# Layer 0 of a three-layer cross-interaction tower: fp32 matmuls or three single-pass matmuls of split products, with a new order of steps

**Profile.** The page is one execution under the profiler, slowest core; times in us unless marked ns, Lnnn a source line. Parts: engine busy times, 40 slices in busy tenths (PEclk is TensorE's granted clock), DMA queues, the critical chain, the costliest instruction groups (busy, mean ns, idle before and its releaser), DMA issues.

```text
span 217.2 us, 3274 instructions; the slowest of 8 cores (212.6 to 217.2 us)
## 1 busy us (share of the span) xinstructions
PE 198.4 (91%) x930; PEld 154.1 (71%) x930; DVE 142.8 (66%) x468; ACT 122.3 (56%) x436; POOL 118.9 (55%) x124
## 2 busy tenths in 40 slices
PE   8784986989989998999899989998999899999995
PEld 8773754767766776677667767776776677877994
DVE  3222679577767786768676967596759676978001
ACT  2203472845875587658665866575657566893002
POOL 3781580582898389838983781358135723673000
PEclk9996597999999999999999999999999999999999
DMA  5487111001796101100110000000000000000000
GB/s 104 100 274 204 13 25 21 3 3 9 199 289 257 11 16 10 22 3 2 10 18 6 1 7 15 2 3 0 2 0 0 0 3 2 2 0 0 3 0 0
DMA packets 9295, 8.89 MB, mean 41 GB/s; under 512 B 6673, under 2 KB 8004, under 8 KB 9150
## 3 DMA queue, kind: packets, MB, share of 16 engines
q1 hardware_dynamic: 7422, 8.19, 13.2%
q0 software_dynamic: 1280, 0.32, 1.8%
q10 hardware_dynamic: 576, 0.19, 0.6%
HBM read 8.41 MB, written 0.28 MB: 40 GB/s over the span
## 4 chain that ended last, share of the span: by engine, by line
PE 65%; DVE 13%; ACT 7%; issue 6%; another core or an unknown queue 5%; DMA 2%; DVEq 0%; ACTq 0%
PE x_ps L594 12%; PE y_ps L618 12%; PE y_ps L624 12%; PE y_ps L621 11%; DVE acc L520 10%; PE spread_ps L576 6%; ACT scaled L391 4%; PE y_ps L682 4%; PE g_ps L634 3%; DMA place_u<-in_place 2%; ACT diag L397 2%; DVE products L479 2%; DVE x_twice L469 1%; PE g_ps L586 1%
## 5 line engine op out<-in xcount | busy, mean ns | idle before, releaser
L520 DVE SCALAR_TENSOR_TENSOR acc<-y_ps,x_t,acc 128x128 f32<-128x128 f32 x320 | 86.8, 342 | 12.9 <-PE y_ps L624 11.6
L391 ACT ACTIVATE scaled<-y_ps,x_t 128x128 f32<-128x128 f32 x240 | 69.3, 374 | 39.1 <-PE y_ps L624 33.4
L618 PE MATMUL y_ps<-w_hi,x_hi 128*128 128x512 f32 (+1 forms) x160 | 72.6, 454 | 0.8 <-issue 0.8
L319 POOL TENSOR_TENSOR scaled<-scaled 128x512 f32<-128x512 f32 x32 | 41.2, 1287 | 56.7 <-ACT scaled L391 54.7
L624 PE MATMUL y_ps<-w_hi,x_lo 128*128 128x512 f32 (+1 forms) x160 | 63.6, 398 | 0.0
L621 PE MATMUL y_ps<-w_lo,x_hi 128*128 128x512 f32 (+1 forms) x160 | 62.8, 393 | 0.0
L288 POOL DMA_INDIRECT got<-in_tables,row_of x40 | 39.4, 986 | 18.3 <-issue 8.2
L397 ACT ACTIVATE diag<-x_t,consts 128x39 f32<-128x39 f32 x128 | 38.9, 392 | 0.0
L618 PEld LDWEIGHTS y_ps<-w_hi,x_hi 128*128 128x128 f32 x160 | 30.5, 191 | 9.5 <-ACT x_hi L383 2.1
L624 PEld LDWEIGHTS y_ps<-w_hi,x_lo 128*128 128x128 f32 x160 | 30.4, 190 | 8.2 <-DVE x_lo L484 1.6
L621 PEld LDWEIGHTS y_ps<-w_lo,x_hi 128*128 128x128 f32 x160 | 30.7, 192 | 5.9
(11 more groups left out here) (75 smaller groups left out, 130.6 us busy)
## 6 DMA issues: line engine op xcount, KB each, us to landing
w_sb<-in_w SPq DMA_DIRECT2D x1, 2496.0 KB
g_sb<-in_w SPq DMA_DIRECT2D x4, 512.0 KB, 8.9
wt_sb<-in_wt SPq DMA_DIRECT2D x1, 768.0 KB
got<-in_tables,row_of POOLq DMA_INDIRECT x40
x_sb<-x_rows SPq DMA_DIRECT2D x14, 39.0 KB
wt_sb<-in_wt SPq DMA_DIRECT2D x1, 512.0 KB
g_sb<-in_w SPq DMA_DIRECT2D x1, 448.0 KB
x_rows<-got SPq DMA_DIRECT2D x28, 8.0 KB, 1.8
```

The costliest lines, as they stand in the source:

```text
L319: nc.gpsimd.tensor_tensor(total, total, scaled[:, k, n, :], ALU.add).then_inc(pool_step, 1)
L391: end = nc.scalar.activation(scaled[:, k, i, m * H:(m + 1) * H], y_ps[:, (NBANK * g + n) % YRING, m * H:(m + 1) * H], ACT.Copy, scale=x0_t ...
L520: nc.vector.scalar_tensor_tensor(into, y_ps[:, (NBANK * g + n) % YRING, m * H:(m + 1) * H], x0_t[:, g, j:j + 1], first if i == 0 else into ...
L618: mm(out, hi, w1_hi[:, cols], start=True, stop=False)
```

**Timings so far.**

| | us |
|---|---|
| median of 3 runs (lowest to highest) | 224.81 (220.22 to 225.70) |
| the profiled execution, its own time | 219.33 |
| its span on the slowest core | 217.2 |
| busy in it: TensorE, VectorE, ScalarE, GpSimd | 198.4, 142.8, 122.3, 118.9 |

**Reference program.**

```python
e = jnp.stack([tbl_f[ids[:, f]] for f in range(39)], axis=1)      # (1024, 39, 16)
def _cin_layer(X0, Xi, W, b):                                      # H = 128
    Wr = W.reshape(H, F0_, Fi)
    return jnp.einsum('hjk,bjd,bkd->bhd', Wr, X0, Xi) + b[None, :, None]
Xi = X0
for W, b in Ws:                                                    # W0, W1, W2
    Xi = _cin_layer(X0, Xi, W, b)
    res.append(Xi.sum(axis=2))
z = jnp.concatenate(res, axis=1)
h = jnp.maximum(jnp.concatenate([z, dense_ctx], axis=1) @ W_top1 + b_top1, 0.0)
h = jnp.maximum(h @ W_top2 + b_top2, 0.0)
y = h @ W_top3
```

**Patch.** From the third pair on, layer 0 takes three single-pass matmuls for each tile (high x high, low x high, high x low) in place of one fp32 matmul. For this ScalarE rounds `w0_sb` once and the products of each pair in four pieces, and VectorE subtracts to get the low parts, once and in four pieces as well. The steps come from two tables, one for the second pair and one for the later ones; the high and low parts of `x0` are made up to a pair earlier. The first two of the five loads of W1 are issued ahead of the wait for the first gathers. The second pair's gathers have a semaphore each, and each is stored when it has landed. The filler matmuls between the first gathers go from 3 to 1.

```diff
+W1_FIRST = 2
...
 JB = N // H
...
-WARM_FIRST, WARM_GATHER, WARM_LAST = 26, 3, 2
+WARM_FIRST, WARM_GATHER, WARM_LAST = 26, 1, 2
...
-SPREAD_AT = {4: (0,), 9: (1,), 13: (2,), 16: (3,)}
-MULTIPLY_AT = {7: (0,), 11: (1,), 14: (2,), 15: (3,)}
-LAYER0_AT = {9: (0,), 13: (1, 2), 16: (3, 4), 18: (5, 6)}
-X0_HI_AT, X0_LO_AT, LEFT_AT, X1_HI_AT, X1_LO_AT = {0: (0,)}, {1: (0,)}, {6: (0,)}, {16: (0,)}, {18: (0,)}
+SPLIT = 2
...
+class Steps:
...
+    def __init__(self, spread, left, multiply, hi, lo, layer0, x0_hi, x0_lo, x1_hi, x1_lo):
...
+FIRST = Steps({7: (0,), 10: (1,), 13: (2,), 16: (3,)}, {6: (0,)}, {8: (0,), 11: (1,), 14: (2,), 15: (3,)}, {}, {},
+              {10: (0,), 13: (1, 2), 16: (3, 4), 18: (5, 6)}, {3: (1,), 19: (2,)}, {5: (1,), 18: (2,)}, {16: (0,)}, {18: (0,)})
+LATER = Steps({2: (0,), 6: (1,), 9: (2,), 11: (3,)}, {3: (0,)}, {4: (0,), 7: (1,), 8: (2,), 12: (3,)},
+              {6: (0,), 9: (1,), 10: (2,), 13: (3,)}, {7: (0,), 11: (1,), 12: (2,), 14: (3,)},
+              {9: (0,), 13: (1, 2), 14: (3, 4), 17: (5, 6)}, {16: (2,)}, {17: (2,)}, {16: (0,)}, {18: (0,)})
...
+def steps(g):
+    return FIRST if g < 2 else LATER
...
 def due(entries, g, banks, n):
...
         x0_sb = sb("x0_sb", [TWICE, NP, PAIR])
-        x0_twice = sb("x0_twice", [TWICE, NP, PAIR], fp32r)
+        x0_twice = sb("x0_twice", [TWICE, KEEP, PAIR], fp32r)
...
         w0_sb = sb("w0_sb", [P0, NT0, H])
+        w0_hi = sb("w0_hi", [P0, NT0, H], fp32r)
+        w0_lo = sb("w0_lo", [P0, NT0, H], fp32r)
         w1_hi = sb("w1_hi", [H, F * H], fp32r)
...
         products = sb("products", [P0, NT0, PAIR])
+        products_hi = sb("products_hi", [P0, NT0, PAIR], fp32r)
+        products_lo = sb("products_lo", [P0, NT0, PAIR], fp32r)
...
         first_gathered = [sem(f"first_gathered{i}") for i in range(NB)]
-        gathered = [None] + [sem(f"gathered{u}") for u in range(1, NP)]
+        second_gathered = [sem(f"second_gathered{i}") for i in range(NB)]
+        gathered = [None, None] + [sem(f"gathered{u}") for u in range(2, NP)]
...
-            for i in range(NB):
-                sp.wait_ge(first_gathered[i], 16)
             for k in range(NBANK // 2):
+                if k == W1_FIRST:
...
+                    for i in range(NB):
+                        sp.wait_ge(first_gathered[i], 16)
                 cols = slice(cols_of(2 * k).start, cols_of(2 * k + 1).stop)
...
-                sp.wait_ge(gathered[u], 16 * NB)
+                if u > 1:
+                    sp.wait_ge(gathered[u], 16 * NB)
                 for i in range(NB):
+                    if u == 1:
+                        sp.wait_ge(second_gathered[i], 16)
                     sp.dma_start(bass.AP(x0_rows, (F * u + FB * i) * PAIR, [[D, PS], [PAIR, FIELDS[i]], [1, D]]),
...
                 sp.wait_ge(stored[u], 16 * NB)
...
             def gather(u, i):
-                done = first_gathered[i] if u == 0 else gathered[u]
+                done = (first_gathered, second_gathered)[u][i] if u < 2 else gathered[u]
                 pool.indirect_dma_start(
...
                     in_offset=bass.IndirectOffsetOnAxis(ap=row_of[0:PS * FIELDS[i], NB * u + i:NB * u + i + 1], axis=0),
...
                 act.wait_ge(x0_loaded[q], 32)
-                nc.scalar.activation(x0_twice[:, q, :], x0_sb[:, q, :], ACT.Copy).then_inc(x0_hi_made, 1)
+                if q >= KEEP:
+                    act.wait_ge(spread_done, NS * (q - KEEP + 1))
+                nc.scalar.activation(x0_twice[:, q % KEEP, :], x0_sb[:, q, :], ACT.Copy).then_inc(x0_hi_made, 1)
...
+            def split_w0_hi():
+                act.wait_ge(w0_folded, 1)
+                nc.scalar.activation(w0_hi[:, :, :], w0_sb[:, :, :], ACT.Copy).then_inc(w0_hi_made, 1)
...
+            def split_products_hi(q, c):
+                ts = SPREADS[c]
+                act.wait_ge(products_made, NS * q + c + 1)
+                if q > SPLIT:
+                    act.wait_ge(products_used, NT0 * (q - 1) + ts[-1] + 1)
+                nc.scalar.activation(products_hi[:, ts[0]:ts[-1] + 1, :], products[:, ts[0]:ts[-1] + 1, :], ACT.Copy).then_inc(products_hi_made, 1)
...
                 act.wait_ge(spread_done, NS * q + 1)
...
                     keep_x1_hi(0)
+            split_w0_hi()
             act.wait_ge(x0_t_kept, 1)
...
                         keep_x0_t(turns(g))
-                    if q is not None and due(X0_HI_AT, g, act_banks(g), n):
-                        keep_x0_hi(q)
                     make_diag(g, range(2 * i, 2 * i + 2))
-                    if q is not None and due(LEFT_AT, g, act_banks(g), n):
-                        keep_left(q)
-                    if q is not None and due(X1_HI_AT, g, act_banks(g), n):
-                        keep_x1_hi(q)
+                    if q is not None:
+                        if due(steps(g).left, g, act_banks(g), n):
+                            keep_left(q)
+                        for c in due(steps(g).hi, g, act_banks(g), n):
+                            split_products_hi(q, c)
+                        for ahead in due(steps(g).x0_hi, g, act_banks(g), n):
+                            if g // 2 + ahead < NP:
+                                keep_x0_hi(g // 2 + ahead)
+                        if due(steps(g).x1_hi, g, act_banks(g), n):
+                            keep_x1_hi(q)
...
                 dve.wait_ge(x0_hi_made, q + 1)
-                nc.vector.tensor_tensor(x0_twice[LOW:TWICE, q, :], x0_sb[LOW:TWICE, q, :], x0_twice[LOW:TWICE, q, :].bitcast(fp32),
+                nc.vector.tensor_tensor(x0_twice[LOW:TWICE, q % KEEP, :], x0_sb[LOW:TWICE, q, :], x0_twice[LOW:TWICE, q % KEEP, :].bitcast(fp32),
                                         ALU.subtract).then_inc(x0_lo_made, 1)
...
             def multiply(q, c):
...
                 dve.wait_ge(spread_done, NS * q + c + 1)
-                if q > 0:
+                if 0 < q <= SPLIT:
                     dve.wait_ge(products_used, NT0 * (q - 1) + ts[-1] + 1)
...
+            def split_w0_lo():
+                dve.wait_ge(w0_hi_made, 1)
+                nc.vector.tensor_tensor(w0_lo[:, :, :], w0_sb[:, :, :], w0_hi[:, :, :].bitcast(fp32), ALU.subtract).then_inc(w0_lo_made, 1)
...
+            def split_products_lo(q, c):
+                ts = slice(SPREADS[c][0], SPREADS[c][-1] + 1)
+                dve.wait_ge(products_hi_made, NS * (q - SPLIT) + c + 1)
+                nc.vector.tensor_tensor(products_lo[:, ts, :], products[:, ts, :], products_hi[:, ts, :].bitcast(fp32),
+                                        ALU.subtract).then_inc(products_lo_made, 1)
...
                 dve.wait_ge(x1_hi_made, q + 1)
...
                 split_w1_lo(n)
+            split_w0_lo()
...
                     if q is not None:
-                        if due(X0_LO_AT, g, dve_banks(g), n):
-                            keep_x0_lo(q)
-                        for c in due(MULTIPLY_AT, g, dve_banks(g), n):
+                        for c in due(steps(g).multiply, g, dve_banks(g), n):
                             multiply(q, c)
-                        if due(X1_LO_AT, g, dve_banks(g), n):
+                        for c in due(steps(g).lo, g, dve_banks(g), n):
+                            split_products_lo(q, c)
+                        for ahead in due(steps(g).x0_lo, g, dve_banks(g), n):
+                            if g // 2 + ahead < NP:
+                                keep_x0_lo(g // 2 + ahead)
+                        if due(steps(g).x1_lo, g, dve_banks(g), n):
                             keep_x1_lo(q)
...
                 for k in range(2):
-                    end = mm(spread_to(q, c)[:, k, :], spread[:, 2 * c + k, :], x0_twice[:, q, :], start=True, stop=True)
+                    end = mm(spread_to(q, c)[:, k, :], spread[:, 2 * c + k, :], x0_twice[:, q % KEEP, :], start=True, stop=True)
                 end.then_inc(spread_done, 1)
...
                     pe.wait_ge(x1_summed, q)
-                pe.wait_ge(products_made, NS * q + (t + 1) // 2 + 1)
-                mm(x1_ps[:, 0:PAIR], w0_sb[:, t, :], products[:, t, :], start=t == 0, stop=t == NT0 - 1).then_inc(products_used, 1)
+                c = (t + 1) // 2
+                if q < SPLIT:
+                    pe.wait_ge(products_made, NS * q + c + 1)
+                    mm(x1_ps[:, 0:PAIR], w0_sb[:, t, :], products[:, t, :], start=t == 0, stop=t == NT0 - 1).then_inc(products_used, 1)
+                    return
+                if q == SPLIT and t == 0:
+                    pe.wait_ge(w0_lo_made, 1)
+                pe.wait_ge(products_hi_made, NS * (q - SPLIT) + c + 1)
+                mm(x1_ps[:, 0:PAIR], w0_hi[:, t, :], products_hi[:, t, :], start=t == 0, stop=False)
+                mm(x1_ps[:, 0:PAIR], w0_lo[:, t, :], products_hi[:, t, :], start=False, stop=False)
+                pe.wait_ge(products_lo_made, NS * (q - SPLIT) + c + 1)
+                mm(x1_ps[:, 0:PAIR], w0_hi[:, t, :], products_lo[:, t, :], start=False, stop=t == NT0 - 1).then_inc(products_used, 1)
...
```

(19 more changed lines are left out.)

**Effect.** The edit cost 5.7% of the run time.

The changed kernel is slower: median 231.94 us of 4 runs (231.85 to 232.21), against 222.51 us of 4 (218.67 to 225.70) for the kernel before; the ratio is 1.057, with a 95% interval of 1.041 to 1.074. The profiled execution took 232.21 us, its slowest core 229.6 us (before: 219.33 and 217.2).

A forecast was written before the change was run, and what follows sets the result against it. TensorE was taken to bound the kernel from 40 to 200 us. The terms summed to 7.8 - 3 + 2 = 6.8 us gained, 218 from the median of 224.8, stated as 216.5 us since the next median may lie lower; range 210 to 223.

The forecast's parts named there:

- The single-pass matmuls save 42 x 0.07 = 2.9 us: Layer 0 on TensorE, seven tiles, six pairs: three single-pass matmuls take 0.36 us against 0.43 in fp32, saving 2.9 us.
- The new steps take 0.52 and 0.30 us of waits off each of six pairs, 4.9 us: TensorE's waits for the low part of x0 (0.52 us) and high part of x1 (0.30) go, saving 4.9 us.
- VectorE gets 2.2 us more a pair, and 3 us of the gains go back in waits: VectorE's subtractions take it from 16.0 to 18.2 us of a pair; waits at the five-bank ring return 3 of 7.8 us.
- The start gains 2 us: At the start, storing gather by gather and spreading later halve TensorE's loss; less 1 us for splitting W0, 2 us gained.
- The strongest way to the other side: VectorE becomes the pace, 226 us: Every spread waits for VectorE's multiplication, 0.6 us four times a pair, giving 226 us; chance of slower 0.10.

**Why the prediction was wrong.**

The prediction was 216.5 us with a range of 210 to 223, faster by 3%. The kernel took 231.9 us in the median; beside the kernel before it is 5.7% slower.

**The main cause.** The change makes the low part of x0 for the pair after next just ahead of the low part of x1 on VectorE, and layer 1 of the next pair cannot go on without the latter. At the first change of pair the piece of x0 itself waits 2.01 us, since the new table puts the high part that it is made from one step later on ScalarE, and TensorE stands still for 2.90 us. On five of the eight cores the granted clock then falls to 0.50 for a while, which costs up to 2.6 us more (the second pair takes 24.16 us on three cores, 25.6 to 26.8 on the others, 21.43 before). At each of the next five changes TensorE waits 1.3 us, and 0.55 us at the last (9.9 us in all seven; the kernel before has no such wait of its matmuls). With the low part of x1 made first on VectorE and the piece of x0 behind it, the second pair took 21.5 to 21.6 us on six of the eight cores (the other two had a lower clock throughout, 22.3 us) and a later one 22.04 in place of 22.80. Put alone into the kernel before, the new place of the two parts of x0 made it 1.53% slower (1.06 to 2.00%), and its second pair took 25.35 us on core 0.

The Trainium skill (PSUM — Partial Sum Buffer, Engine vs sequencer instructions) says that the queues of ScalarE, VectorE and GpSimd are strict FIFO. The trace agrees: nothing on VectorE overtook the piece that waited 2.01 us.

Of the 12.4 us that the slowest core lost (217.2 to 229.6), that exchange gives back 26.81 - 21.54 = 5.3 in the second pair and 113.51 - 109.90 = 3.6 in the five after it, 8.9 us in all. The split as it was placed is 3.3 us more (core 0 took 169.0 us from the second x1 to the end with the split and 165.7 with layer 0 in fp32, both with the low part of x1 first). The new steps are 0.8 us (164.9 in the kernel before), and the start gave 0.4. These four are read on different cores, so their sum of 12.6 is good to some 0.2 us.

**The split costs by its place.** With the order mended, a pair took 22.04 us with the split and 21.52 us with layer 0 in fp32. With four tiles of layer 0 one step later on TensorE it took 21.39 us with the split.

The steps of the prediction, one by one:

- *The single-pass matmuls save 42 x 0.07 = 2.9 us.* Right as a cost of TensorE: with their waits taken out (the third matmul reading the high products, no subtraction) a pair took 21.00 us, 0.52 less than in fp32, and 7 x 0.07 is 0.49. The Trainium skill (FP8 and Floating Point Precision, TensorE Precision Notes) counts four passes for true fp32, where the split takes three. The trace agrees roughly: a tile takes 0.43 us in fp32, 3.7 times the 0.117 us of one single-pass matmul, and 0.35 us in three.
- *The new steps take 0.52 and 0.30 us of waits off each of six pairs, 4.9 us.* This step failed, and it is the main one. The two numbers were idle times of the weight loads, which overlap the matmuls. The matmuls themselves lost less, as their starts show: 0.26 us between two that come 0.23 us apart without a wait, and 0.49 us at the spread, so some 0.3 us a pair and not 0.82 (an estimate from these rows of the kernel before):

```profile
73.98 0.40 PE L624 MATMUL y_ps<-w_hi,x_lo 128*128 128x512 f32 x1
74.24 0.44 PE L618 MATMUL y_ps<-w_hi,x_hi 128*128 128x384 f32 x1
...
78.15 0.39 PE L624 MATMUL y_ps<-w_hi,x_lo 128*128 128x512 f32 x1
78.64 0.49 PE L576 MATMUL spread_ps<-x_twice,spread 103*117 103x256 f32 x2
```

Both waits went, and larger ones took their place. Making x0 early put it in the way of x1, the 9.9 us above. With the order mended and layer 0 in fp32 a pair still took 21.52 us, the kernel before 21.44: making x1 earlier on ScalarE is worth nothing while its low part stands behind a bank of 1.13 us on VectorE, and TensorE waits 0.55 us for it.
- *VectorE gets 2.2 us more a pair, and 3 us of the gains go back in waits.* The extra was 2.9 us (0.42 + 1.13 + 0.68 + 0.68). The multiplications that release the next spread did not make TensorE wait longer: 14 waits of 6.8 us in all before, 14 of 6.9 us after (core 0). TensorE waited about 0.86 us a pair for low products, because four tiles of layer 0 stood one step too early. With these tiles a step later a pair took 21.39 us, while VectorE's busy time rose from 73.63 to 75.04 us of 85.
- *The start gains 2 us.* The second pair's x1 was made 0.4 us earlier on the slowest cores (52.28 and 51.85 us) and 0.7 us earlier in the mean of eight. The first x1 came 2.4 us sooner on the slowest core, but not in the mean of eight (23.7 us before, 23.8 after). TensorE's one wait of 2.28 us became two on the slowest core, 1.91 us for a bank on VectorE and 1.52 us for the low part of x0: by the chain of waits of after, below, VectorE was behind with the splitting of W1 and W0. The first of the two is 1.9 us on core 0 as well, and 1.0 us without the splitting of W0. TensorE fell to half clock as before (0.43 us for 512 columns):

```profile
30.71 1.00 DVE w_lo L533
...
35.88 0.70 DVE x_twice L518
36.63 0.78 PE spread_ps L639 x2
37.41 0.43 PE y_ps L691
```

Before, the half clock at this place was seen from 35.2 us on. None of the changes at the start was tried alone.

- *The strongest way to the other side: VectorE becomes the pace, 226 us.* The sign came, the mechanism did not: TensorE's waits were for single late pieces, and a version in which VectorE is busy 88% of the time (75.04 us of 85) kept the pair at the length of before.

The range was too narrow at the top because each removed wait was counted as gained without following what the moved piece now stood in front of.

With the low part of x1 first and the four tiles a step later, the whole change took 218.75 us in the fastest of four runs, against 218.28 us in the fastest of seven of the kernel before. The mended change is level: what the split gives (0.5 us a pair) is used up by the waits of 0.55 us for the low part of x1 and 0.3 us for the low products, which the kernel before does not have.

**What to carry to other kernels.**

When a piece is moved ahead on an engine that runs in order, list what stands behind it there and who waits for that: work for the pair after next belongs behind work for the next one. A wait that is removed on the bounding engine counts only once the next input of the same instruction is seen to be earlier as well, and its size is read from the starts of the matmuls, not from the idle time of the weight loads. The length of one steady period, read from equal instructions on one core, told versions apart to some 0.1 us where whole times differed by 10 us from run to run.

**What the runs showed of the hardware.**

VectorE's subtractions from SBUF took longer while GpSimd was at work. In the changed kernel the same subtraction of 117x512 took 0.68 us in twelve cases with no GpSimd addition beside it and 1.13 us in the six with one. That of 39x256 took 0.89 us at five changes of pair of the changed kernel, beside a GpSimd addition. With the low part of x1 made first it started 0.05 us before GpSimd and took 0.42 us, and the addition took 1.51 to 1.53 us in place of 1.29. The lines are of the changed kernel:

```profile
139.45 0.74 POOL L359 TENSOR_TENSOR scaled<-scaled 128x256 f32<-128x256 f32 x1
139.61 1.13 DVE L538 TENSOR_TENSOR products_lo<-products,products_hi 117x512 fp32r<-117x512 f32 x1
```

The Trainium skill (SBUF — State Buffer, SBUF: two separate sides) says that a VectorE operation with two SBUF inputs and a GpSimd operation that reads SBUF take a shared pair of ports in turn; these durations agree.

The granted clock did not follow from the wait alone: of eight cores with the same wait of 2.9 us in one execution, three kept 2.4 GHz and five fell to 1.2 GHz for a while, at up to 2.6 us.
